# Self-attention: weights turned unscaled, the product scaled by turned inverse sums, and the tiles' work interleaved

**Profiler page.** One profiled execution on the slowest core, in us unless ns is written; L12 is line 12 of the kernel. 1 busy time (PEld: TensorE's weight loads), 2 busy tenths in 40 slices (PEclk: granted clock), 3 DMA queues, 4 the chain that ended last, 5 costly groups with the idle time before them and its releaser, 6 DMA issues.

```text
span 1440.0 us, 27044 instructions
## 1 busy us (share of the span) xinstructions
PE 1353.3 (94%) x10534; PEld 1083.8 (75%) x10534; DVE 803.2 (56%) x1737; ACT 664.5 (46%) x1156; POOL 392.5 (27%) x286
## 2 busy tenths in 40 slices
PE   7999999999999999999897799989879999999998
PEld 5979779797887979788544447844447789999996
DVE  3674666637675477746546664575635234444445
ACT  4373553636345363644415333422134446666663
POOL 3412123030221313123033347620016740000021
PEclk9999999999999999999999889999988999999999
DMA  6212022021220202113022121120091359999993
GB/s 232 74 34 71 31 75 83 23 74 45 64 71 17 89 31 91 43 60 129 27 102 77 58 104 59 59 100 17 7 331 29 118 177 357 369 359 352 369 363 127
DMA packets 35984, 176.30 MB, mean 122 GB/s; under 512 B 8929, under 2 KB 9105, under 8 KB 27554
## 3 DMA queue, kind: packets, MB, share of 16 engines
q1 hardware_dynamic: 32930, 166.59, 32.5%
q0 software_dynamic: 2944, 8.17, 1.6%
HBM read 160.55 MB, written 14.20 MB: 121 GB/s over the span
## 4 chain that ended last, share of the span: by engine, by line
PE 38%; DVE 7%; POOL 3%; issue 2%; ACT 2%; DMA 0%; POOLq 0%; DVEq 0%; ACTq 0%
PE ps L1561 19%; PE ps L1594 16%; DVE arena L1409 1%; PE ps L1569 1%; POOL arena L695 1%; DVE dU_lo L1518 1%; PE ps L1977 1%; DVE amax L1263 1%; DVE arena L1254 0%; POOL slot_rows L672 0%; DVE arena L1275 0%; PE ps L1796 0%; PE ps L1684 0%; POOL u_lo L632 0%; POOL x L609 0%
## 5 line engine op out<-in xcount | busy, mean ns | idle before, releaser
L538 POOL TENSOR_TENSOR c_lo<-xn,c_hi 128x1024 fp32r<-128x1024 f32 x64 | 157.1, 2457 | 484.8 <-ACT c_hi L742 484.8
L1561 PE MATMUL ps<-arena 128*128 128x128 f32 (+4 forms) x1680 | 219.5, 308 | 8.8 <-DVE arena L1254 4.1
L1561 PEld LDWEIGHTS ps<-arena 128*128 128x128 f32 (+3 forms) x1680 | 177.6, 183 | 42.9 <-issue 23.3
L1594 PE MATMUL ps<-wv_hi,c_hi 128*128 128x256 f32 x512 | 149.3, 292 | 5.5 <-issue 5.5
L1594 PE MATMUL ps<-wv_lo,c_hi 128*128 128x256 f32 x512 | 146.1, 285 | 0.0
L1594 PE MATMUL ps<-wv_hi,c_lo 128*128 128x256 f32 x512 | 146.0, 285 | 0.0
L1684 PE MATMUL ps<-ident,arena 128*128 128x128 f32 x1024 | 136.2, 279 | 7.8 <-DVE arena L1120 6.2
L1136 DVE CUSTOM_DVE_ANT_0 arena<-ps,arena,mx 128x512 f32<-128x512 f32 x192 | 135.5, 748 | 7.0 <-issue 7.0
L1684 PEld LDWEIGHTS ps<-ident,arena 128*128 128x128 f32 x1024 | 109.8, 141 | 36.4 <-DVE arena L1120 13.4
L1518 DVE TENSOR_TENSOR dU_lo<-arena,dU_hi 128x1024 fp32r<-128x1024 f32 x76 | 88.0, 1221 | 83.1 <-ACT dU_hi L992 83.1
L759 ACT ACTIVATE arena<-arena,negm 128x2048 f32<-128x2048 f32 x64 | 127.9, 1999 | 12.0 <-DVE negm L1146 12.0
(11 more groups left out here) (288 smaller groups left out, 2649.3 us busy)
## 6 DMA issues: line engine op xcount, KB each, us to landing
arena<-in_m SPq DMA_DIRECT2D x42, 2048.0 KB, 8.0
xn<-in_ctx SPq DMA_DIRECT2D x64, 512.0 KB, 3.5
arena<-in_w SPq DMA_DIRECT2D x8, 1024.0 KB, 7.0
y_rows<-arena SPq DMA_DIRECT2D x1, 7680.0 KB, 34.3
arena<-in_mask SPq DMA_DIRECT2D x4, 1024.0 KB, 4.6
y_rows<-arena SPq DMA_DIRECT2D x16, 256.0 KB, 7.5
arena<-in_wqkv SPq DMA_DIRECT2D x1, 3072.0 KB, 13.0
arena<-in_wm SPq DMA_DIRECT2D x1, 2048.0 KB, 7.4
```

The costliest lines, as they stand in the source:

```text
L538: nc.gpsimd.tensor_tensor(c_lo[:, n % 2, :, :], cx[n % 2], c_hi[:, n % 2, :, :].bitcast(F32), ALU.subtract)\
L1561: return nc.tensor.matmul(out, lhsT, rhs, start=(k == 0), stop=(k == n - 1))
L1594: ins = nc.tensor.matmul(out, x_(k), y_(k), start=start and k == 0 and i == 0, stop=stop and k == chunks - 1 and i == 2)
```

**Old kernel.**

- median of 3 runs: 1443.12 us (1441.7 to 1444.92)
- profiled execution, its own time: 1441.7 us
- its span: 1440.0 us
- TensorE matmul busy in the span: 1353.3 us (94%)
- VectorE busy: 803.2 us (56%)
- ScalarE busy: 664.5 us (46%)
- GpSimd busy: 392.5 us (27%)
- mean granted clock of TensorE: 0.974

**Reference program.**

```python
x = x + _L0_attn_ref(_layernorm(x, axis=-1), w_qkv, b_qkv, w_out, b_out)

def _L0_attn_ref(x, w_qkv, b_qkv, w_out, b_out):
    B, S, _ = x.shape
    qkv = jnp.einsum('bsi,oi->bso', x, w_qkv) + b_qkv
    qkv = qkv.reshape(B, S, 3, N_HEADS, D_K).transpose(2, 0, 3, 1, 4)
    q, k, v = (qkv[0], qkv[1], qkv[2])
    ...
    q = _rope(q, cos, sin)
    k = _rope(k, cos, sin)
    scale = 1.0 / math.sqrt(D_K)
    scores = jnp.einsum('bhqd,bhkd->bhqk', q.astype(jnp.float32), k.astype(jnp.float32)) * scale
    causal = jnp.tril(jnp.ones((S, S), dtype=bool))
    scores = jnp.where(causal, scores, jnp.finfo(jnp.float32).min)
    ex = jnp.exp(scores - jnp.max(scores, axis=-1, keepdims=True))
    attn = ex / (jnp.sum(ex, axis=-1, keepdims=True) + 1e-08)
    o = jnp.einsum('bhqk,bhkd->bhqd', attn, v)
    o = o.transpose(0, 2, 1, 3).reshape(B, S, D_MODEL)
    out = jnp.einsum('bsi,oi->bso', o, w_out) + b_out
    return out
```

**Patch.** The exponentials are no longer scaled on GpSimd. TensorE turns them as they are, and half of the copies from PSUM are ScalarE's. The inverse sums are spread on VectorE to 32 columns per head, turned by TensorE into bank 1, copied by ScalarE, and multiplied into the weighed product where VectorE copied it before. The row products go through banks 0 and 1 alone, and the work of different tiles is interleaved on all engines: the scores of tiles 0 and 1 stand between row products, and the output rows of tiles 0 and 1 ahead of the last weighing.

```diff
-QKV_BANK = (0, 1, 4, 5)
...
+        rb2 = kb(160, H, DH)
+        r_sb2 = kb(78, KC, S)
...
             nc.gpsimd.memset(b2blk[0:B * E0], 0.0).then_inc(pool_zeroed, 1)
-            for t in range(B):
-
-                heads = s2[t % 2].rearrange("p m (j k) -> p (m j) k", k=S)
-                pool.wait_ge(s2_inverse, t + 1)
-                for h in (0, HH):
-                    nc.gpsimd.tensor_tensor(heads[:, h:h + HH, :], heads[:, h:h + HH, :],
-                                            asum[:, t, h:h + HH].unsqueeze(2).to_broadcast([P, HH, S]), ALU.mult)\
-                        .then_inc(s2_norm, 1)
...
+            def pT2_copies(t):
+                if t >= 1:
+                    act.wait_ge(o2_ready, t)
+                for m in (2, 3):
+                    act.wait_ge(p2_transposed, KC * t + m + 1)
+                    nc.scalar.activation(pT2[:, m, :], ps[:, 4 + m % 2, :], ACT.Copy).then_inc(pT2_act, 1)
+
+            def r_copy(t):
+                act.wait_ge(r_ready, 2 * B + t + 1)
+                if t >= 1:
+                    act.wait_ge(o2_evac, t)
+                nc.scalar.activation(r_sb2, ps[:, 1, :].rearrange("p (m s) -> p m s", s=S), ACT.Copy).then_inc(r_copied, 1)
+
             kblk_copy(0)
+            exp_half(0, 0)
+            exp_half(0, 1)
             kblk_copy(1)
-            for t in range(B):
-                exp_tile(t)
-                if t + 2 < B:
-                    kblk_copy(t + 2)
-
+            exp_half(1, 0)
+            exp_half(1, 1)
+            pT2_copies(0)
+            kblk_copy(2)
+            r_copy(0)
+            exp_half(2, 0)
+            pT2_copies(1)
+            r_copy(1)
+            kblk_copy(3)
+            exp_half(2, 1)
+            exp_half(3, 0)
+            pT2_copies(2)
+            exp_half(3, 1)
+            r_copy(2)
+            pT2_copies(3)
+            r_copy(3)
...
-            def inverse_sums(t):
+            def spread_inverse(t):
 
                 dve.wait_ge(s2_exp, H * (t + 1))
                 link(nc.vector.tensor_scalar(asum[:, t, :], asum[:, t, :], 1e-8, None, ALU.add))
-                nc.vector.reciprocal(asum[:, t, :], asum[:, t, :]).then_inc(s2_inverse, 1)
-
-            def self_weigh(t):
-                for m in range(KC):
+                link(nc.vector.reciprocal(asum[:, t, :], asum[:, t, :]))
+                if t >= 1:
+                    dve.wait_ge(r_ready, 2 * B + t)
+                nc.vector.tensor_copy(rb2, asum[:, t, :].unsqueeze(2).to_broadcast([P, H, DH])).then_inc(rb_ready, 1)
+
+            def pT2_copies(t):
+                if t >= 1:
+                    dve.wait_ge(o2_ready, t)
+                for m in (0, 1):
                     dve.wait_ge(p2_transposed, KC * t + m + 1)
-                    nc.vector.tensor_copy(pT2[:, m, :], ps[:, 4 + m % 2, :]).then_inc(pT2_ready, 1)
-                if t + 3 < B:
-                    qT_copy(t + 3)
+                    nc.vector.tensor_copy(pT2[:, m, :], ps[:, 4 + m, :]).then_inc(pT2_ready, 1)
+
+            def oT_scaled(t):
+                dve.wait_ge(r_copied, 2 * B + t + 1)
                 dve.wait_ge(o2_ready, t + 1)
-                nc.vector.tensor_copy(oT[:, :, S * t:S * t + S], ps[:, t % 2, :].rearrange("p (m s) -> p m s", s=S))\
-                    .then_inc(o2_evac, 1)
+                nc.vector.tensor_tensor(oT[:, :, S * t:S * t + S], ps[:, 0, :].rearrange("p (m s) -> p m s", s=S), r_sb2,
+                                        ALU.mult).then_inc(o2_evac, 1)
...
+            spread_inverse(1)
+            masked_half(2, 0)
+            pT2_copies(1)
+            masked_half(2, 1)
+            qT_copy(3)
+            oT_scaled(1)
+            spread_inverse(2)
+            masked_half(3, 0)
+            dve.wait_ge(x_biased, 2 * B)
+            out_added(0)
+            pT2_copies(2)
+            masked_half(3, 1)
+            oT_scaled(2)
+            out_added(1)
+            spread_inverse(3)
+            pT2_copies(3)
+            nc.vector.tensor_copy(tile_of, ident[0:B, 0:B].unsqueeze(2).to_broadcast([B, B, P])).then_inc(mean_ready, 1)
+            normalise(2, 0)
+            normalise(2, 1)
+            out_added(2)
+            oT_scaled(3)
+            normalise(2, 2)
+            out_added(3)
+            normalise(2, 3)
             xnT_last(2)
...
+            def turn_inverse(t):
+                pe.wait_ge(rb_ready, 4 * B + t + 1)
+                if t >= 1:
+                    pe.wait_ge(r_copied, 2 * B + t)
+                else:
+                    pe.wait_ge(qkv_evac, 3 * B)
+                for m in range(KC):
+                    ins = nc.tensor.transpose(ps[:, 1, S * m:S * m + S], rb2[:, HPC * m:HPC * m + HPC, :], ident[:, :])
+                ins.then_inc(r_ready, 1)
...
+            for n in range(3):
+                qkv_row(0, n)
+            turn_xn(1, B - 1)
+            qkv_row(1, 0)
+            qkv_row(1, 1)
+            xn_turned(1, B - 1)
+            turn_qk(0)
+            qkv_row(1, 2)
+            qkv_row(2, 0)
+            self_scores(0)
+            qkv_row(2, 1)
+            turn_qk(1)
+            qkv_row(2, 2)
+            qkv_row(3, 0)
+            self_scores(1)
+            qkv_row(3, 1)
+            turn_weights(0)
+            turn_qk(2)
+            qkv_row(3, 2)
+            self_weigh(0)
+            turn_inverse(0)
+            self_scores(2)
+            turn_weights(1)
+            turn_inverse(1)
+            turn_qk(3)
+            self_weigh(1)
             pe.wait_ge(wout_loaded, 16)
-            for t in range(1, B):
-                self_scores(t)
-                self_weigh(t - 1)
-
             pe.wait_ge(qT_ready, B)
+            out_rows(0)
+            self_scores(3)
+            turn_weights(2)
+            turn_inverse(2)
             pe.wait_ge(kblk_ready, HPC * B)
-            out_rows(0)
-            self_weigh(B - 1)
-            for t in range(1, B):
-                out_rows(t)
-                turn_xn(2, t - 1)
+            out_rows(1)
+            self_weigh(2)
+            turn_weights(3)
+            turn_inverse(3)
+            out_rows(2)
+            pe.wait_ge(pT2_act, 2 * B)
+            turn_xn(2, 0)
+            self_weigh(3)
+            turn_xn(2, 1)
+            out_rows(3)
+            pe.wait_ge(s2_masked, KC * B)
+            turn_xn(2, 2)
```

More of the change, by code:

```diff
@@ L301, in build @@
         qT_psum, kT_psum, qT_ready, kblk_ready = sem("qT_psum"), sem("kT_psum"), sem("qT_ready"), sem("kblk_ready")
-        s2_ready, s2_masked, s2_max, s2_exp, s2_norm = (sem(n) for n in ("s2_ready", "s2_masked", "s2_max", "s2_exp", "s2_norm"))
-        p2_transposed, pT2_ready = sem("p2_transposed"), sem("pT2_ready")
-        s2_inverse = sem("s2_inverse")
+        s2_ready, s2_masked, s2_max, s2_exp = (sem(n) for n in ("s2_ready", "s2_masked", "s2_max", "s2_exp"))
+        p2_transposed, pT2_ready, pT2_act = sem("p2_transposed"), sem("pT2_ready"), sem("pT2_act")
         o2_ready, o2_evac, out2_ready = sem("o2_ready"), sem("o2_evac"), sem("out2_ready")
@@ L833, in kblk_copy, with exp_half @@
                         .then_inc(kblk_ready, 1)
[L835 to L839, removed]
+            def exp_half(t, half):
+                act.wait_ge(s2_max, 2 * t + half + 1)
+                for h in range(HH * half, HH * half + HH):
                     part = s2[t % 2][:, h // HPC, S * (h % HPC):S * (h % HPC) + S]
@@ L842, in exp_tile @@
                                          accum_out=asum[:, t, h:h + 1]).then_inc(s2_exp, 1)
+            def pT2_copies(t):
[9 more added lines that the diff above has]
+                nc.scalar.activation(r_sb2, ps[:, 1, :].rearrange("p (m s) -> p m s", s=S), ACT.Copy).then_inc(r_copied, 1)
             kblk_copy(0)
+            exp_half(0, 0)
+            exp_half(0, 1)
             kblk_copy(1)
-            for t in range(B):
-                exp_tile(t)
-                if t + 2 < B:
-                    kblk_copy(t + 2)
-            root(2, 0)
-            for t in range(1, B):
[L854 to L858, removed]
+            exp_half(1, 0)
[14 more added lines that the diff above has]
+            r_copy(3)
+            root(2, 0)
+            root(2, 1)
+            xnT_copy(2, 0)
+            root(2, 2)
+            xnT_copy(2, 1)
+            lead_x(2, 0, x0_hi)
+            lead_x(2, 1, x0_hi)
+            xnT_copy(2, 2)
+            root(2, 3)
+            lead_x(2, 2, x0_hi)
+            xnT_copy(2, 3)
+            lead_x(2, 3, x0_hi)
             def lead_up(e):
@@ L1226, in _, with qkv_row, rope @@
             dve.wait_ge(wqkv_loaded, 32)
[L1228 to L1232, removed]
+            def qkv_row(t, n):
+                dve.wait_ge(qkv_ready, 3 * t + n + 1)
+                nc.vector.tensor_tensor(qkv[:, t, D * n:D * n + D], ps[:, (3 * t + n) % 2, :],
+                                        bqkv[:, D * n:D * n + D], ALU.add).then_inc(qkv_evac, 1)
+            def rope(t):
                 dve.wait_ge(qkv_evac, 3 * t + 2)
```

(82 more changed lines are left out.)

**Forecast.** The prediction took a per-tile loop through TensorE, VectorE, ScalarE and GpSimd to bound self-attention's second half. A 5 us gain behind the last exponential, less 1 us for a low clock, gave 1439 us, range 1433 to 1445.

**Effect.** The edit saved 0.72% of the run time.

The changed kernel takes 1433.17 us in the median (1432.01 to 1433.87), the kernel before 1443.47 us beside it (1441.7 to 1444.92). The ratio is 0.9928, with a 95% interval of 0.9911 to 0.9946: 10.3 us, or 0.7%, are gone.

What follows compares the result with a forecast made beforehand.

Steps and rivals of the forecast that it cites:

- the 4 us that were forecast: Whole kernel: 5 us gained behind the last exponential, less 1 us given back for a low TensorE clock.
- the last exponential ends about where it does now: Self-attention: with the new order, the last exponential still ends near 815 us, so the gain lies behind it.
- The walk through the new order: Self-attention: following the reordered work with existing row durations, which put the last exponential's end near 815 us.
- behind the last exponential 16 to 17 us instead of 22: End of self-attention: 16 to 17 us follow the last exponential instead of 22, a gain of 5 us.
- its first reason, GpSimd's 3.8 us: End of self-attention: GpSimd's 3.8 us of scaling counted in the 22 us that follow before the change.
- Its second reason, output products moved ahead of the last weighing: End of self-attention: of three 3.44 us output products behind the last weighing, only one stays there.
- GpSimd bounds the loop of a tile: Self-attention's second half: GpSimd's scaling, twice 1.9 us per tile, is part of the engine loop that bounds it.
- ScalarE and VectorE wait for each other at each tile: Self-attention: in-order queues cost two more waits of 4 us, giving 1447 us; chance of a slower kernel 0.12.
- 1 us given back to a low clock: End of self-attention: TensorE idle before the last output products would run them slower, costing 1 us of the gain.

**Why the direction was right and the size was not.**

The main cause of the 10.3 us (1443.47 to 1433.17) is the front of the new order: the scores of tiles 0 and 1 and the first turns of weights run between the single row products of a later tile, instead of behind all three of them. With only this front put back the kernel took 1443.68 us (ratio to before 0.9994, interval 0.9982 to 1.0006), and with only GpSimd's scaling put back it took 1427.83 to 1431.35 us, depending on where the sums are inverted. So in the new order the new scaling gains nothing. In the old order, put in alone, it gained a little: 1440.70 us, ratio 0.9972 (0.9959 to 0.9985). The front was not run alone in the kernel before. Nor was ScalarE's half of the copies of turned weights: every kernel with the new front has it, and so has the one with the front put back, which gained nothing.

In the changed kernel the first exponential starts 9.5 us earlier than before, with the stage begun at the same time (735.02 and 735.10 us). Before, and after:

```profile
763.73 0.40 ACT L841 ACTIVATE arena<-arena,amax 128x128 f32<-128x128 f32 x1 [2.00 <-DVE amax L1264]
```

```profile
754.25 0.40 ACT L830 ACTIVATE arena<-arena,amax 128x128 f32<-128x128 f32 x1 [6.98 <-DVE amax L1282]
```

- **Forecast: 1439 us, in a range of 1433 to 1445.** Measured: 1433.17 us, at the very edge. The direction was right, the gain about 2.5 times the 4 us that were forecast. That the time still lies in the range is luck: the front, without which nothing is gained, is not in the sum.
- **Forecast: "the last exponential ends about where it does now".** This is the step that failed. It started at 808.11 us, against 814.04. The walk through the new order went by the durations of the rows, sixteen exponentials of 388 ns a tile and their accumulator reads of 187 ns. Added one behind the other they would take 9.2 us; the walk is not written out, so whether that misled it stays open. The timeline of ScalarE in the changed kernel shows that each row starts about 0.09 us before the one ahead of it ends:

```profile
769.36 0.40 ACT L830 ACTIVATE arena<-arena,amax 128x128 f32<-128x128 f32 x1 [6.39 <-DVE amax L1282]
769.67 0.18 ACT L830 ACTIVATION_READ_ACCUMULATOR arena<-arena,amax 128x1 f32 x1
769.76 0.38 ACT L830 ACTIVATE arena<-arena,amax 128x128 f32<-128x128 f32 x1
770.05 0.18 ACT L830 ACTIVATION_READ_ACCUMULATOR arena<-arena,amax 128x1 f32 x1
770.15 0.38 ACT L830 ACTIVATE arena<-arena,amax 128x128 f32<-128x128 f32 x1
```

  From start to start it is 0.39 us, so a tile takes 6.2 us, 3 us less than its rows added up. The interleaved row products were named in the prediction, but had no term in its sum. With them put back as they were, and the rest of the change kept, the last exponential started 85.6 us into the stage, against 73.0 with them interleaved and 79.0 before the change.
- **Forecast: behind the last exponential 16 to 17 us instead of 22.** Measured from its start: 17.3 instead of 22.8. This term was right in size, its first reason, GpSimd's 3.8 us, only in part. Before the change GpSimd scales the last tile from 817.48 to 821.23 us, while TensorE weighs the tile before it until 820.76 us, and the chain that ended last has no row of it. With GpSimd scaling again in the new order 16.9 us followed when the sums were inverted early, and 20.5 when they were inverted where the changed kernel does it. Its second reason, output products moved ahead of the last weighing, was worth 2.2 us of the stage, and nothing that the whole time shows (1432.88 against 1433.17 us). A part is the clock: added matmuls alone, in the kernel before, shortened this stretch from 22.8 to 20.4 us.
- **Forecast: GpSimd bounds the loop of a tile.** It did not. In the old order it scales one tile while VectorE masks the next (tile 0 from 778.36 to 782.11 us, with tile 1's masks from 778.20 us); with the new scaling alone in the old order the stage shortened by 0.5 us, and the kernel took 1440.70 us (ratio 0.9972).
- **Forecast, as the way to a slower kernel: ScalarE and VectorE wait for each other at each tile.** They do: ScalarE waited 6.4 us for the mask and maximum ahead of tile 1 (the row at 769.36 above). But its chain starts 9.5 us earlier, and the last exponential still gains 6 us.
- **Forecast: 1 us given back to a low clock.** The sign was wrong. TensorE waits less in the new order, 9.4 us instead of 17.6 between 757 and 826 us, and its granted clock rose, to 1.00 until 805 us. Only behind the longest wait left, 3.5 us ahead of the last turns, is it lower, 0.91 and 0.92 in the last two stretches of 10 us. There the forecast came true: the output product behind that wait takes 4.22 us, the last one 3.70. How much a clock is worth here was measured on the kernel before: eleven matmuls that nobody reads, put into TensorE's waits, raised the clock to 1.00 and took 7.3 us off the median; in the one profile of it the stage is 5.7 us shorter.

By these numbers the 11.5 us of the stage are about 8.2 us less waiting, less some 1.8 us for sixteen new turns (four like turns take 0.44 us at full clock), and the rest, about 5 us, the clock. The last is a remainder, close to the 5.7 us of the added matmuls. An estimate from the traces agrees: TensorE's busy time times the share of the clock that was missing, summed over the stage in stretches of 2 us, gives 6.9 us before and 1.7 after. With the front alone put back it gives 7.3 us, and TensorE is idle for 16.2 us of the stage instead of 9.4: so of the 12.7 us by which the two stages differ some 7 are waiting and some 5.6 the clock, by that estimate. No run of the new order sets the clock apart from the waits.

Of the stage's 11.5 us the profiled pair keeps 7.9. The rest is lost, in this pair, among the experts behind it, whose code is the same: their first reload of weights is issued 46.9 us behind the stage's end before and 48.6 us after, the second 24.2 and 25.7 us behind the first. Two places in those stretches, by busy time and clock, before:

```profile
865.00:869.00 4.00, 4.00 (x17) 3.29 (x16) 2.74 (x4) 1.15 (x2) 0.87 (x1) 0.91 0.00 0
...
893.00:897.00 4.00, 4.00 (x19) 3.31 (x18) 1.96 (x3) 1.32 (x2) 3.20 (x3) 1.00 0.00 0
```

and after (each 11.5 us earlier):

```profile
853.50:857.50 4.00, 4.00 (x11) 3.13 (x10) 2.29 (x4) 0.04 (x1) 0.00 (x0) 0.50 0.01 2
...
881.50:885.50 4.00, 4.00 (x11) 3.20 (x12) 0.00 (x0) 0.00 (x0) 3.60 (x3) 0.59 0.00 0
```

TensorE is busy in all four, but at 0.50 and 0.59 of the full clock after the change: behind the routing, and behind a pause in which TensorE waits for GpSimd, its clock comes back later. That is read from one pair of profiles and was not tested, and such differences may be chance: ahead of the stage, too, the code is the same, and yet the stage begins at 735.02 us in the kernel before, at 736.68 with the added matmuls and at 732.57 with the new scaling in the old order. It also bears on the comparison of scalings: the fastest of them, 1427.83 us, has a stage only 0.9 us shorter than the changed kernel. In its profile the time behind the stage is 5.6 us shorter, so its 5.3 us are no measure of the arithmetic.

**What to carry to other kernels.**

Where one stage is dense on an engine (the row products) and the next waits on others (scores, exponentials, turns), cut the dense stage up and let the chain of the next begin inside it: that gained more here than taking work out of the chain. Before counting an engine's rows in a walk, look at the pitch from start to start, not at the sum of their durations. And read a change's worth from its stage as well as from the total, since the time outside the stage, with the same code, differed by several microseconds from profile to profile.

**What the runs showed of the hardware.**

More work made the kernel before faster: eleven added matmuls, 7.3 us less, with the granted clock at 1.00 where it was 0.72 to 0.85.

In the new order VectorE and GpSimd rotate a tile at the same time, and both take longer. In the changed kernel VectorE's second and third operation of a rotation take 0.68 and 0.69 us for tile 0, when GpSimd is already done with it (lines of the timeline, as above):

```profile
737.01 0.68 DVE L1259 TENSOR_TENSOR arena<-arena,cossin 128x512 f32<-128x512 f32 x1
737.72 0.69 DVE L1261 TENSOR_TENSOR arena<-arena 128x512 f32<-128x512 f32 x1
...
745.20 1.78 DVE L1259 TENSOR_TENSOR arena<-arena,cossin 128x512 f32<-128x512 f32 x1
747.01 1.65 DVE L1261 TENSOR_TENSOR arena<-arena 128x512 f32<-128x512 f32 x1
```

They take 1.78 and 1.65 us for tile 1, and GpSimd's own, which run meanwhile, 1.74 and 1.60 us instead of 1.3:

```profile
744.69 1.74 POOL L556 TENSOR_TENSOR arena<-arena,cossin 128x512 f32<-128x512 f32 x1
746.51 1.60 POOL L560 TENSOR_TENSOR arena<-arena 128x512 f32<-128x512 f32 x1
```

The Trainium skill, "SBUF — State Buffer", section "Who interferes with whom", says that a VectorE instruction with two inputs in SBUF contends with a GpSimd instruction that reads SBUF; both rotations are of that kind, and the rows agree. It costs VectorE some 2 us in each of tiles 1 and 2, which the gain of the new order more than covers.
